# Position attention: residual sums moved to TensorE, ScalarE and an adding transfer, all products on GpSimd

## What was changed

- VectorE no longer adds the residual. TensorE puts the residual into the projection's PSUM bank first, as a product of the identity with `x_back`, and adds the projection onto it; ScalarE copies the sum to `ha`.
- `rr` and its store are gone. The stage's input x3 now lies in the first rows of `rows_all`, and one transfer per turn, issued by GpSimd, adds `ha` to it in DRAM.
- The last unit's value products move from VectorE to GpSimd: a turn has 16 product units there and not 15, over the same 3 buffers.
- The softmax maxima `mx` and inverse sums `rs` lie in a PSUM bank and not in SBUF.
- The next block of `x_back` is loaded when the last projection of the turn before is ready, and not when the sum has been added.

```diff
     GROUPS = ((0, 4), (4, 8))
-    UNITS = 2 * N - 1
+    UNITS = 2 * N
     ORDER = {
-        "vector": (("front", 0), ("scores", 0), ("add", 0), ("scores", 1), ("add", 1), ("scores", 2), ("add", 2),
-            ("scores", 3), ("add", 3), ("less_max", 0), ("scores", 4), ("scores", 5), ("moments", 0), ("scores", 6),
-            ("probabilities", 0), ("scores", 7), ("less_max", 1), ("values", 0), ("values", 1), ("values", 2),
-            ("probabilities", 1), ("values", 3), ("last_products", 0), ("values", 4), ("values", 5), ("values", 6),
-            ("values", 7)),
+        "vector": (("front", 0), ("scores", 0), ("scores", 1), ("scores", 2), ("scores", 3),
+            ("less_max", 0), ("scores", 4), ("scores", 5), ("moments", 0), ("scores", 6), ("probabilities", 0), ("scores", 7),
+            ("less_max", 1), ("values", 0), ("values", 1), ("values", 2), ("probabilities", 1), ("values", 3),
+            ("values", 4), ("values", 5), ("values", 6), ("values", 7)),
         "scalar": (("front", 0), ("copies", 0), ("exponentials", 0), ("copies", 1), ("copies", 2),
             ("exponentials", 1), ("tail", 0), ("copies", 3), ("turned", 0)),
         "pool": (("products", 0), ("products", 1), ("products", 2), ("front", 0), ("products", 3), ("products", 4),
-            ("products", 5), ("products", 6), ("products", 7), ("tail", 0), ("products", 8), ("products", 9),
-            ("products", 10), ("products", 11), ("products", 12), ("products", 13), ("products", 14)),
+            ("products", 5), ("sum", 0), ("products", 6), ("products", 7), ("tail", 0), ("products", 8), ("products", 9),
+            ("products", 10), ("products", 11), ("products", 12), ("products", 13), ("products", 14),
+            ("products", 15)),
         "tensor": (("front", 0), ("tail", 0), ("project", 0)),
     }
-    OF_NEXT, OF_LAST = ("front", "copies"), ("tail", "add", "moments")
+    OF_NEXT, OF_LAST = ("front", "copies"), ("tail", "sum", "moments")
     BUFS = 3
-    assert UNITS % BUFS == 0
     with ExitStack() as ctx:
         def sb(name, shape, dt=F32):
             return ctx.enter_context(nc.sbuf_tensor("c_" + name, shape, dt))
...
         ht = sb("ht", [P, 2, DC, 2 * P])
         qkv = [sb(f"qkv{k}", [P, N, KV * GW]) for k in range(2)]
         prod = sb("prod", [P, BUFS, R, N, KV, HD])
-        prod_last = sb("prod_last", [P, R, N, KV, HD])
         sc = sb("sc", [P, N * R, N, KV])
-        mx = sb("mx", [P, N * R, KV])
         sh = sb("sh", [P, N * R, N, KV])
         ex = sb("ex", [P, N * R, N, KV])
         sm = sb("sm", [P, N * R, KV])
-        rs = sb("rs", [P, N * R, KV])
         pn = sb("pn", [P, N * R, N, KV])
         ao = sb("ao", [P, N, KV, R, HD])
         aot = sb("aot", [P, 2, DC, 2 * P])
         ha = sb("ha", [P, N, D])
-        rr = sb("rr", [P, N, D])
         n2 = sb("n2", [P, N, D])
         xt = sb("xt", [P, 2, DC, 2 * P])
         lg = sb("lg", [P, N, E8])
...
         t_bank, p_bank, q_bank = ([bank(f"{name}{k}") for k in range(2)] for name in "tpq")
         l_bank = bank("l")
+
+        small_bank = bank("small")
+        mx = small_bank[:, 0:N * R * KV].rearrange("p (a g) -> p a g", g=KV)
+        rs = small_bank[:, 256:256 + N * R * KV].rearrange("p (a g) -> p a g", g=KV)
         consts = sig("consts", 1, 0, 16)
         xf_in = sig("xf_in", 1, 0, 16)
...
         t2_copied = sig("t2_copied", NP2, 1)
         p_ready = sig("p_ready", NP2, 2)
         p_read = sig("p_read", NP2, 2)
-        rr_done = sig("rr_done", 1)
         n2_done = sig("n2_done", NP2, 1)
         t3_ready = sig("t3_ready", NP2, 1)
         t3_copied = sig("t3_copied", NP2, 1)
         l_ready = sig("l_ready", NP2, 2)
         l_copied = sig("l_copied", 1, 1)
-        rr_out = sig("rr_out", 1, 1, 16)
+        sum_out = sig("sum_out", 1, 0, 16)
         xn_out = sig("xn_out", 1, 1, 16)
         lg_out = sig("lg_out", 1, 1, 16)
         block = ctx.enter_context(nc.Block())
...
                 sp.dma_start(x_front[:], at_positions(x3, 0)).then_inc(xf_in.sem, 16)
                 sp.dma_start(x_back[:], at_positions(x3, 0)).then_inc(xb_in.sem, 16)
                 load_front(1)
-
-            def store_sum(j):
-                sp.wait_ge(rr_done.sem, rr_done.at(j))
-                sp.dma_start(at_positions(resid, j), rr[:]).then_inc(rr_out.sem, 16)
             def store_tail(j):
                 sp.wait_ge(n2_done.sem, n2_done.at(j, NP2 - 1))
...
             def turn(j, parity, has_tail, has_front):
                 if has_tail:
-                    store_sum(j - 1)
+                    sp.wait_ge(p_ready.sem, p_ready.at(j - 1, NP2 - 1))
                     sp.dma_start(x_back[:], at_positions(x3, j)).then_inc(xb_in.sem, 16)
                 if has_front and j != NT - 2:
                     load_front(j + 2)
...
                 for p in range(NP2 + 1):
                     if p < NP2:
+                        if before:
+                            before(p)
                         source_wait(j, ready, p)
                         turn_pair(p)
                     if p:
...
                 turned(lambda s, k: n2[:, s, k * P:k * P + P], t3_ready, t3_copied, j, products)
             def turn(j, parity, has_tail, has_front):
+                def residual(p):
+
+                    if p == 0:
+                        pe.wait_ge(xb_in.sem, xb_in.at(j))
+                    pe.wait_ge(p_read.sem, p_read.at(j, p - 2))
+                    pe.matmul(p_bank[p % 2][:, :], eye[:, :],
+                              x_back[:, 2 * p:2 * p + 2, :].rearrange("p t d -> p (t d)"), start=True, stop=False)
+
                 def products(p):
-
-                    pe.wait_ge(p_read.sem, p_read.at(j, p - 2))
                     for s in (2 * p, 2 * p + 1):
                         for k in range(DC):
                             mm = pe.matmul(p_bank[p % 2][:, (s % 2) * D:(s % 2) * D + D],
                                            aot[:, p % 2, k, (s % 2) * P:(s % 2) * P + P], wp[:, k, :],
-                                           start=(k == 0), stop=(k == DC - 1))
+                                           start=False, stop=(k == DC - 1 and s % 2 == 1))
                     mm.then_inc(p_ready.sem, 1)
                 def project(_):
                     turned(lambda s, k: ao[:, s].rearrange("p g r d -> p (g r d)")[:, k * P:k * P + P], t2_ready,
-                           t2_copied, j, products)
+                           t2_copied, j, products, residual)
                 in_order("tensor", {"front": lambda _: front(j + 1, 1 - parity), "tail": lambda _: tail(j - 1),
                                     "project": project}, has_tail, has_front)
...
                     exp_done.sem, 1)
             def turn(j, parity, has_tail, has_front):
+                def copy_sum(p):
+                    if p == 0 and j:
+                        act.wait_ge(sum_out.sem, sum_out.at(j - 1))
+                    act.wait_ge(p_ready.sem, p_ready.at(j, p))
+                    act.activation(ha[:, 2 * p:2 * p + 2, :].rearrange("p t d -> p (t d)"), p_bank[p % 2][:, :],
+                                   ACT.Copy).then_inc(p_read.sem, 1)
+
                 def turned(_):
                     for p in range(NP2):
                         act.wait_ge(t2_ready.sem, t2_ready.at(j, p))
                         act.wait_ge(p_ready.sem, p_ready.at(j, p - 2))
                         act.activation(aot[:, p % 2].rearrange("p c t -> p (c t)"), t_bank[p % 2][:, :],
                                        ACT.Copy).then_inc(t2_copied.sem, 1)
+                        if p:
+                            copy_sum(p - 1)
+                    copy_sum(NP2 - 1)
                 in_order("scalar", {"front": lambda _: norm_front(j + 1), "tail": lambda _: tail(j - 1),
                                     "copies": lambda p: front_pairs(j + 1, 1 - parity, (p,)),
...
                 if s == 0:
                     dve.wait_ge(t2_ready.sem, t2_ready.at(j, -1))
-                if s < N - 1:
-                    dve.wait_ge(prod_ready.sem, prod_ready.at(j, N + s))
-                    src = prod[:, (N + s) % BUFS]
-                else:
-                    dve.drain()
-                    src = prod_last
+                dve.wait_ge(prod_ready.sem, prod_ready.at(j, N + s))
+                src = prod[:, (j * UNITS + N + s) % BUFS]
                 for r in range(R):
                     ins = dve.tensor_reduce(ao[:, s, :, r, :], src[:, r, 0:s + 1].rearrange("p t g d -> p g d t"), AX.X,
                                             ALU.add)
-                if s < N - 1:
-                    ins.then_inc(prod_read.sem, 1)
-                    dve.drain()
-                    ins = dve.sem_inc(ao_done.sem, 1)
-                else:
-                    ins.then_inc(ao_done.sem, 1)
-
-            def add_residual(j, p):
-                hp = slice(2 * p, 2 * p + 2)
-                if p == 0:
-                    dve.wait_ge(xb_in.sem, xb_in.at(j))
-
```

(60 more changed lines are left out.)

## What the kernel has to compute

```python
# S = 8 sequences here ("s", "t"), B = 1024 positions ("b"), H = 256, 8 groups of 2 query heads, 16 wide
ln1 = _ln(hidden_states, ln1_weight, ln1_bias)
qkv = (ln1 @ qkv_weight.T).reshape(S, B, N_KV, (Q_PER_KV + 2) * HEAD_DIM)
q, k, v = ...
scores = jnp.einsum('sbhd,tbhd->bhst', q, k) / jnp.sqrt(jnp.float32(HEAD_DIM))
attn = jax.nn.softmax(jnp.where(causal[None, None], scores, NEG), axis=-1)
attn_out = jnp.einsum('bhst,tbhd->sbhd', attn, v).reshape(S, B, H)
hidden_after_attn = hidden_states + attn_out @ proj_weight.T
x = _ln(hidden_after_attn, ln2_weight, ln2_bias).reshape(-1, H)
# ... router, top 2 of 8 experts, moe ...
out = hidden_after_attn + moe
x = _layernorm(hidden_states + out)          # hidden_states is counted twice in this sum
```

## Baseline

| what | value |
|---|---|
| median of the timed runs | 3391.18 us |
| the profiled execution's own time; its span | 3399.7 us; 3397.9 us |
| span: VectorE busy, GpSimd busy, TensorE busy | 75%, 42%, 83% |
| 1939.10 to 1996.70 us (57.60 us of this stage): VectorE busy | 55.29 us |
| the same: GpSimd busy | 47.26 us |
| the same: TensorE busy, at a mean granted clock of 0.76 | 41.82 us |
| the same: ScalarE busy | 25.84 us |
| inverse standard deviations on GpSimd, one of two in a turn: start 1954.85, end 1957.42 us | 2.57 us |
| the last tail: VectorE's residual additions, from the first (2204.03 us) to the norm moments (2211.58 us) | 7.55 us |

### One profiled run, no edit

How to read it: one execution, slowest core, us unless ns; L and a number is a source line. 1 busy time by engine, 2 the same in 40 slices (tenths; PEclk the granted TensorE clock), 3 DMA queues, 4 the chain that set the end, 5 groups by cost and what they waited for, 6 DMA issues and landing times. The chain is left out here.

```text
span 3397.9 us, 47645 instructions
## 1 busy us (share of the span) xinstructions
PE 2832.1 (83%) x16804; PEld 1853.0 (55%) x16836; DVE 2536.9 (75%) x5371; ACT 1354.9 (40%) x2077; POOL 1441.3 (42%) x1568
## 2 busy tenths in 40 slices
PE   5888888769999999999946777524899999999992
PEld 2445444424444444444324554422798999989992
DVE  4888888768888888888629999948666666666663
ACT  2445444226666666666733444210212122121223
POOL 0223332302433432343348788613445455455534
PEclk8999999869999999999967777655999999999996
DMA  2222232274554444545021222131333343333226
GB/s 84 99 100 99 100 112 99 84 153 81 96 102 77 91 99 72 102 96 88 23 72 50 83 68 75 51 90 34 70 70 57 59 73 69 60 57 71 48 32 212
DMA packets 205408, 276.63 MB, mean 81 GB/s; under 512 B 39441, under 2 KB 162834, under 8 KB 201746
## 3 DMA queue, kind: packets, MB, share of 16 engines
q1 hardware_dynamic: 174450, 230.96, 26.3%
q0 software_dynamic: 30720, 42.62, 8.3%
HBM read 164.11 MB, written 109.40 MB: 80 GB/s over the span
## 5 line engine op out<-in xcount | busy, mean ns | idle before, releaser
L990 ACT ACTIVATE b_pt<-b_s 128x1024 f32<-128x1024 f32 (+3 forms) x768 | 603.6, 810 | 347.3 <-PE b_s L938 272.5
L1016 DVE TENSOR_REDUCE b_cmax<-b_ring 128x1 f32<-128x512 f32 (+2 forms) x704 | 464.7, 686 | 74.2 <-PE b_ring L895 54.5
L2213 ACT ACTIVATE e_hid<-e_h 128x512 f32<-128x512 f32 x320 | 191.7, 599 | 755.2 <-PE e_h L2171 720.2
L895 PE MATMUL b_ring<-b_aug_k,b_aug_q 108*128 108x512 bf16 (+3 forms) x1536 | 454.7, 337 | 44.2 <-DMA b_aug_k<-d_split 24.3
L2130 POOL DMA_INDIRECT d_rows_all<-e_out,e_row x160 | 265.3, 1658 | 288.4 <-DVE e_out L2275 251.8
L938 PE MATMUL b_s<-b_aug_q,b_aug_k 111*128 111x512 bf16 (+3 forms) x1280 | 383.3, 318 | 1.1 <-ACT b_pt L990 0.9
L2185 PE MATMUL e_o<-e_w_high,e_hid_high 128*128 128x256 f32 x1280 | 362.6, 283 | 0.0
L2185 PE MATMUL e_o<-e_w_low,e_hid_high 128*128 128x256 f32 x1280 | 362.2, 283 | 0.0
L2185 PE MATMUL e_o<-e_w_high,e_hid_low 128*128 128x256 f32 x1280 | 359.3, 281 | 0.0
L1124 POOL TENSOR_SCALAR_AFFINE_SELECT b_pt<-b_pt 128x512 f32<-128x512 f32 x256 | 162.5, 635 | 437.2 <-ACT b_pt L990 437.2
L1013 DVE CUSTOM_DVE_ANT_0 b_ring<-b_ring,b_mask_f 128x384 f32<-128x384 f32 (+1 forms) x512 | 314.6, 636 | 31.4 <-PE b_ring L895 25.4
(11 more groups left out here) (243 smaller groups left out, 5709.9 us busy)
## 6 DMA issues: line engine op xcount, KB each, us to landing
d_split<-a_parts SPq DMA_DIRECT2D x64, 384.0 KB, 2.6
b_aug_q<-d_split SPq DMA_DIRECT2D x192, 128.0 KB, 4.2
b_aug_k<-d_split SPq DMA_DIRECT2D x192, 128.0 KB, 6.8
d_v<-a_vs SPq DMA_DIRECT2D x8, 2048.0 KB, 6.3
b_v<-d_v SPq DMA_DIRECT2D x16, 1024.0 KB, 10.6
e_w_full<-in_w SPq DMA_DIRECT2D x16, 1024.0 KB, 5.4
a_xt<-in_xT SPq DMA_DIRECT2D x8, 1024.0 KB, 7.2
a_xs<-in_x SPq DMA_DIRECT2D x8, 1024.0 KB, 5.4
```

The source lines that it names most:

```text
L895: mm = pe.matmul(own, q[0:SCORE_ROWS, hd, t * P:t * P + P], k[0:SCORE_ROWS, hd, 512 * kc:512 * kc + n_keys], start=n_keys > P, stop=not di ...
L990: act.activation(pt[:, k % 3, 2 * pair:2 * pair + 2, 0:n], s_bank[pair][:, :, 0:n], ACT.Exp).then_inc(exp_done.sem, 1)
L1016: dve.tensor_reduce(cmax[:, g, h0:h0 + heads, t, kc], by_head, AX.X, ALU.max).then_inc(ring_read.sem, 1)
L2213: act.activation(hid[:, n % HID, :], h_bank[n % H_BANKS][:, :], ACT.Gelu).then_inc(gelu_done.sem, 1)
```

## Forecast, written ahead of the run

VectorE, the limit before, would drop to 42.5 us; GpSimd's 50.1 us plus waits makes 54.5, with transfer issue 56.5 a turn. Seven turns cost 9 us, the end returns about 2.5, net about +6: 3397 us, range 3383 to 3420.

## On the chip

Change in run time: -0.81%.

The changed kernel takes 3362.11 us (median of 4, 3360.29 to 3365.8) against 3390.73 us (3389.6 to 3391.18): ratio 0.9919, 95% interval 0.9904 to 0.9935, so 0.8% or 28.6 us faster. The profiled executions differ by more, 3397.9 to 3361.4 us of span, because the one of before took 3399.7 us, 9.0 us over its median, and its surplus lies ahead of this stage: the first front's moments end 9.2 us later in it. The stage itself, from the end of those moments (1755.84 and 1746.64 us) to the issue of the last store of logits (2231.56 and 2194.13 us), fell from 475.7 to 447.5 us, by 28.2 us. That is the whole result.

The account below looks back on a forecast made before the run.

Parts of the forecast that it names:

- a turn of 56.5 us: Changed kernel's turn: 54.5 us before the adding transfer's issue, likeliest 2 us for that; 1.3 us longer than before.
- VectorE bounds the stage, and a turn of 55.15 us is its load: Kernel before, moments of the front to end of last value sum: VectorE sets the 55.15 us with hardly a gap.
- 8.6 us of additions: Each turn on VectorE: four `ha` additions of 0.68 us and four `rr` additions of 1.48 us are taken off.
- GpSimd gains about 4.8 us of products and has 50.1 us of work: GpSimd's turn: about 45.3 us of work, plus two value products over eight key sequences at about 4.8 us, makes 50.1.
- Waits of 1.5, 1.5 and 1.4 us: GpSimd's waits each turn: 1.5 us for a buffer, 1.5 for the front's moments, 1.4 for the second group of probabilities.
- Issuing the adding transfer costs 1.5 to 4 us, likeliest 2: On GpSimd each turn: issuing the transfer of 1024 rows of 1 KB takes 1.5 to 4 us, likeliest 2.
- The end gives back about 2.5 us: End of the stage: about 2.5 of its 7.55 us saved, as ScalarE copies each sum while TensorE works on.
- TensorE's extra products fit into its idle time: On TensorE each turn: the extra four products fit into its idle time.
- The strongest way to the other side: GpSimd's score products reach value-product speed, transfer issue under 1 us: turn about 54 us, kernel 3381 us; faster 0.22.

## Afterwards

### Why the prediction was wrong

It forecast 3397 us, most likely slower, from a turn of 56.5 us; the kernel took 3362.11 us, with a turn of 51.66 us. A turn is the work on one block of 128 positions, and the stage has eight.

**The main cause of the gain is that VectorE and GpSimd stopped holding each other up.** In the kernel before, VectorE's two multiplications of 1024 elements, the last unit's value products, took 4.0 us while GpSimd multiplied beside them, and GpSimd's six products in that stretch took 10.71 us. A VectorE addition of 512 elements with both sources in SBUF took 1.47 to 1.88 us beside GpSimd's products and 0.69 us when GpSimd stood idle. With those multiplications left on VectorE, the rest as changed and one of their sources moved to PSUM, they took 2.35 us and GpSimd's six 8.74, and the kernel 3367.89 us against 3380.64 us with both sources in SBUF: 12.8 of the 18.5 us between the latter and the changed kernel (3362.11 us), without moving any work off VectorE. Putting the softmax maxima and inverse sums back into SBUF made a turn 0.75 us longer, 6 us in eight. Together that is about 19 of the 28.6 us. Three multiplications of no use, added to the changed kernel where VectorE waits, cost 10 us with both sources in SBUF (3372.72 us) and nothing with one in PSUM (3362.67 against 3362.11 us without any). The Trainium skill, SBUF — State Buffer, Who interferes with whom, says that a VectorE instruction with two SBUF inputs contends with a GpSimd instruction that reads SBUF. The same page of the Trainium skill, Summary: rules for kernel authors, adds that the second of the two to issue is fully blocked until the first finishes. The rows agree wherever GpSimd ran multiplications: with both sources in SBUF VectorE's operation, GpSimd's or both were longer, and with one source in PSUM neither was. They do not agree for GpSimd's power operation on 8 elements (1.67 us from 1933.58 us, in the kernel before): an addition with two SBUF sources that started 0.28 us into it took 0.69 us, as with GpSimd idle.

Point by point:

- *VectorE bounds the stage, and a turn of 55.15 us is its load.* Half wrong; the two halves of a turn have different limits. VectorE had hardly a gap, but from 1932.96 to 1963.37 us GpSimd had none either. In the half of the turn from the front's moments to the second probabilities both were full, so 8.6 us of additions taken off VectorE could not shorten it much. With the last products kept on VectorE the rest of the change brought 11.2 us in all (3380.64 us); about 6 of them go to the maxima and inverse sums in PSUM, which leaves about 5 us for the residual's move, the adding transfer and the dropped store together. Only in the other half, from the second probabilities to the next front's moments, did VectorE alone set the pace.
- *GpSimd gains about 4.8 us of products and has 50.1 us of work.* This step failed. The price per element was taken from a mean over seven sizes of products, of which two had been held up (1058 ns for 384 elements and 1051 for 512, 2471 for 768 and 1707 for 896), and the old products were kept at their old length. The new pair takes 3.9 us (1930 ns each), the other units fell by 3.5 us, and all products together went from 40.2 to 40.5 us. With the inverse deviations that is 45.6 us and not 50.1: 4.5 us too much, nearly the whole miss of 4.8 us a turn. The sum had no term for the products that would get shorter.
- *Waits of 1.5, 1.5 and 1.4 us.* Right in kind and nearly in size: 1.65 for a buffer, 1.63 for the front's moments, 1.80 us for the second probabilities, 0.7 us more together than forecast.
- *Issuing the adding transfer costs 1.5 to 4 us, likeliest 2.* Right in kind, and just under its low end. Its row lasts 1.58 us, the next product starts 1.03 us after the row's start, and the four products behind it took 9.26 us in place of about 9.0 before (62.9 us in seven turns): some 1.3 us. Until the next product it is 1.0 us less than forecast, which makes up for the longer waits. The Trainium skill, DMA: Bandwidth & Descriptors, Anatomy of one DMA, calls descriptor generation small and variable; here 1024 rows cost no more to issue than an indirect transfer of 128 (1.66 us).
- *The end gives back about 2.5 us.* Wrong in sign: from the last value sum to the last moments it took 8.96 us (2165.16 to 2174.12) and 7.47 before. TensorE was still at earlier pairs of sequences there: the identity products of the last two pairs waited 0.75 and 0.69 us for ScalarE to copy an earlier pair out of PSUM, and the first three copies came 4.0 us apart.
- *TensorE's extra products fit into its idle time.* Right: busy 43.06 us of 51.64.
- *The strongest way to the other side: without VectorE's two-operand SBUF work the score products run as fast as the value products, the transfer costs under 1 us, 3381 us.* The mechanism was named and under-sized: it was applied to the score products alone. They gave 1.0 us a turn net (23.48 to 22.45 us, with the four behind the transfer longer) and did not reach the value products' speed (1263 against 1057 ns for 512 elements); the value products gave 2.5 us more.

### What to carry to other kernels

Where VectorE and GpSimd work side by side, look for operations longer than larger ones of the same kind: they have been held up, and their mean is no price for work to be moved. Try a source in PSUM for such a VectorE operation before moving it to another engine; here a small tile (maxima, inverse sums, one unit's probabilities) was enough, and for one unit's probabilities it brought 12.8 of the 18.5 us that moving that unit's products brought. Split a turn in which the engines work on different blocks at once at its handovers, and find the limit of each half: where both engines are full, relieving only one of them gives little.

### What the runs showed that was not expected

- A source of only 128 elements in SBUF, read four times over, was enough to make the engines hold each other up, and small operations lost the most for their length: beside it GpSimd's `shift` (8 elements, part of the norm) went from 0.20 to 0.73 us, and VectorE's multiplication of 256 elements by the inverse sums took 1.56 us with the sums in SBUF and 0.42 with them in PSUM.
- GpSimd's 16 product units took as long as 15 had (40.5 and 40.2 us).
- Relieving different halves of the turn added up within the noise: moving only the last products brought 19.8 us, all the rest of the change without them 11.2 us, and the whole change 28.6 us.
